# Cross-attention: sums of four heads in four quarters of the columns; products with the inverse sums in odd steps only, six slots of weighed values

### What is the reference?

```python
def _L0_xattn_ref(q, k, v):          # k and v are both ctx
    qh = q.reshape(b * h, d // h, m)     # 32 heads x 64 x 512
    kh = k.reshape(b * h, d // h, -1)
    vh = v.reshape(b * h, c // h, -1)
    qk = jnp.einsum('bdm,bdn->bmn', qh, kh) * scale
    sm = jax.nn.softmax(qk, axis=-1)
    ret = jnp.einsum('bmn,bcn->bcm', sm, vh)
    return ret.reshape(b, c, m)
...
x = x + _L0_attn_ref(_layernorm(x), Wq, Wk, Wv, Wo)
x = x + _L0_xattn_ref(_layernorm(x), ctx_2048, ctx_2048)
x = x + _L0_ffn_ref(_layernorm(x), w_gate, w_up, w_down)
```

### Which lines change?

The sums over the partitions are made for four heads at once: each head takes 32 of the 128 columns instead of 64. `total` gets eight slots, placed over memory that an earlier stage has used. One DMA gathers four rows of sums, and the reciprocal covers 32 partitions, every fourth body, an odd one (4q+13). `rden` gets two slots, `y` six. The products with `rden` and the additions to `tok` move from body 2p+13 to 2p+17, and the bodies run to `HEADS_X + 16` instead of `HEADS_X + 12`, so that more of them stand beside feed-forward bodies.

```diff
-        C_LAST, D_LAST, E_LAST = TILES + 3, HEADS_X + 12, TILES + 4
+        C_LAST, D_LAST, E_LAST = TILES + 3, HEADS_X + 16, TILES + 4
 ...
+        def quad_due(i, behind):
+            s = i - behind
+            return s // 4 if s >= 0 and s % 4 == 0 and s < HEADS_X else None
 ...
 # sync, attend_context(i), last part
-                p = pair_due(i, 11)
-                if p is not None:
-                    sp.wait_ge(inv_done, p + 1)
-                    sp.dma_start(scr["inv"][2 * RUNS * p:2 * RUNS * (p + 1), :], inv[:, p % 2, :]).then_inc(inv_out, 16)
-                p = pair_due(i, 12)
-                if p is not None:
-                    sp.wait_ge(inv_out, 16 * (p + 1))
-                    if due(p):
-                        sp.wait_ge(y_done, p)
-                    for a in range(2):
-                        at = RUNS * (2 * p + a)
-                        sp.dma_start(rden[a * H:(a + 1) * H, :], ...).then_inc(rden_in, 16)
+                q = quad_due(i, 13)
+                if q is not None:
+                    sp.wait_ge(inv_done, q + 1)
+                    sp.dma_start(scr["inv"][4 * RUNS * q:4 * RUNS * (q + 1), :], inv[:, q % 2, :]).then_inc(inv_out, 16)
+                q = quad_due(i, 14)
+                if q is not None:
+                    sp.wait_ge(inv_out, 16 * (q + 1))
+                    for p in (2 * q, 2 * q + 1):
+                        if due(p - 1):
+                            sp.wait_ge(y_done, p - 1)
+                        for a in range(2):
+                            at = RUNS * (2 * p + a)
+                            sp.dma_start(rden[a * H:(a + 1) * H, p % 2, :], ...).then_inc(rden_in[p % 2], 16)
 ...
 # gpsimd
-                p = pair_due(i, 13)
+                p = pair_due(i, 17)
                 if p is not None:
                     pool.wait_ge(y_done, p + 1)
-                    nc.gpsimd.tensor_tensor(tok[:, p, :], y[:, p % UNROLL, :], tok[:, p, :], ALU.add).then_inc(x2_done, 1)
+                    nc.gpsimd.tensor_tensor(tok[:, p, :], y[:, p % YSLOTS, :], tok[:, p, :], ALU.add).then_inc(x2_done, 1)
 ...
 # scalar
-                    for a in range(2):
-                        act.dma_start(few[a * RUNS:(a + 1) * RUNS, p % 2, :],
-                                      den[a * H:a * H + 1, :].rearrange("o (r c) -> o r c", r=RUNS)).then_inc(few_in, 16)
+                    act.dma_start(few[:, q % 2, :], den[0:3 * PART + 1:PART, :].rearrange("a (r c) -> a r c", r=RUNS)).then_inc(few_in, 16)
 ...
 # vector
-                p = pair_due(i, 10)
-                if p is not None:
-                    dve.wait_ge(few_in, 32 * (p + 1))
-                    nc.vector.reciprocal(inv[:, p % 2, :], few[:, p % 2, :]).then_inc(inv_done, 1)
+                q = quad_due(i, 13)
+                if q is not None:
+                    dve.wait_ge(few_in, 16 * (q + 1))
+                    nc.vector.reciprocal(inv[:, q % 2, :], few[:, q % 2, :]).then_inc(inv_done, 1)
                 ...
-                p = pair_due(i, 13)
+                p = pair_due(i, 17)
                 if p is not None:
-                    dve.wait_ge(rden_in, 32 * (p + 1))
+                    dve.wait_ge(rden_in[p % 2], 32 * (p // 2 + 1))
                     dve.wait_ge(y_kept, p + 1)
-                    nc.vector.tensor_tensor(y[:, p % UNROLL, :], y[:, p % UNROLL, :], rden[:], ALU.mult).then_inc(y_done, 1)
+                    nc.vector.tensor_tensor(y[:, p % YSLOTS, :], y[:, p % YSLOTS, :], rden[:, p % 2, :], ALU.mult).then_inc(y_done, 1)
 ...
 # tensor
-                for a in range(2):
-                    last = nc.tensor.matmul(p2_bank("sum", p)[a * H:(a + 1) * H, :], keep["ones64"][:], total[:, 2 * (p % 2) + a, :], start=True, stop=True)
+                for a in range(4):
+                    last = nc.tensor.matmul(p2_bank("sum", q)[a * PART:(a + 1) * PART, :], keep["ones64"][:, 0:PART], total[:, (4 * q + a) % TSLOTS, :],
+                                            start=True, stop=True)
 ...
-                p = pair_due(i, 8)
-                if p is not None and p < LATE_SUMS:
-                    sum_probs(p)
+                q = quad_due(i, 10)
+                if q is not None and q < QUADS - 1:
+                    sum_probs(q)
```

More of the change, by code:

```diff
@@ L896, in rest_of_layer @@
     HEADS_X = BATCH * XHEADS
-    PAIRS = HEADS_X // 2
+    PAIRS, QUADS = HEADS_X // 2, HEADS_X // 4
+    PART = P // 4
     SCALE = float(XROWS) ** -0.5
     BANKS = 3
-    PSLOTS, QSLOTS, LSLOTS = 5, 4, 3
+    PSLOTS, QSLOTS, LSLOTS, YSLOTS, TSLOTS = 5, 4, 3, 6, 8
     NB = FF // 512
@@ L920, in rest_of_layer @@
         vt = m.sb("vt", [P, UNROLL, KD, H])
-        halves = m.sb("halves", [P, 2, DIM]); total = m.sb("total", [P, UNROLL, DIM])
+        halves = m.sb("halves", [P, 2, DIM]); total = over("total", [P, TSLOTS, DIM], nc.sbuf_top)
         mx = m.sb("mx", [P, 2, H // 2]); mt = m.sb("mt", [P, 2, H // 2])
-        den = m.sb("den", [P, DIM]); few = m.sb("few", [2 * RUNS, 2, H]); inv = m.sb("inv", [2 * RUNS, 2, H])
-        rden = m.sb("rden", [P, DIM]); y = m.sb("y", [P, UNROLL, DIM])
+        den = m.sb("den", [P, DIM]); few = m.sb("few", [4 * RUNS, 2, H]); inv = m.sb("inv", [4 * RUNS, 2, H])
+        rden = m.sb("rden", [P, 2, DIM]); y = m.sb("y", [P, YSLOTS, DIM])
         stats = m.sb("stats", [P, 2, 6]); mv = m.sb("mv", [P, 2, 2]); rstd = m.sb("rstd", [P, 2]); shift = m.sb("shift", [P, 2]); veps = m.sb("veps", [P, 2])
@@ L958, in rest_of_layer @@
         first_total, second_total = m.sem("first_total"), m.sem("second_total")
-        few_in, inv_done, inv_out, rden_in = (m.sem(s) for s in ("few_in", "inv_done", "inv_out", "rden_in"))
+        few_in, inv_done, inv_out, rden_in = m.sem("few_in"), m.sem("inv_done"), m.sem("inv_out"), m.sems("rden_in", 2)
         y_kept, y_done, x2_done = m.sem("y_kept"), m.sem("y_done"), m.sem("x2_done")
@@ L1002, in rest_of_layer @@
                     p2_use["s", i - 4, n] = len(p2_use)
-            if i >= 8 and i % 2 == 0 and (i - 8) // 2 < PAIRS:
-                p2_use["sum", (i - 8) // 2] = len(p2_use)
+            if i >= 10 and (i - 10) % 4 == 0 and (i - 10) // 4 < QUADS:
+                p2_use["sum", (i - 10) // 4] = len(p2_use)
         P1_USES, P2_USES = len(p1_use), p2_use["s", HEADS_X - 1, STEP - 1] + 1
-        LATE_SUMS, LAST_SUM_BODY = PAIRS - 2, E_FIRST + 2
+        LAST_SUM_BODY = E_FIRST + 2
         def p1_bank(*key):
@@ L1011, in p2_bank @@
         def p2_bank(*key):
-            return p2[SBANKS - 1] if key[0] == "sum" and key[1] >= LATE_SUMS else p2[p2_use[key] % SBANKS]
+            return p2[SBANKS - 1] if key == ("sum", QUADS - 1) else p2[p2_use[key] % SBANKS]
         def pair_due(i, behind):
@@ L1093, in attend_context @@
                                  ).then_inc(vt_in[p % 2], 16)
-                p = pair_due(i, 11)
-                if p is not None:
-                    sp.wait_ge(inv_done, p + 1)
-                    sp.dma_start(scr["inv"][2 * RUNS * p:2 * RUNS * (p + 1), :], inv[:, p % 2, :]).then_inc(inv_out, 16)
-                p = pair_due(i, 12)
-                if p is not None:
-                    sp.wait_ge(inv_out, 16 * (p + 1))
-                    if due(p):
-                        sp.wait_ge(y_done, p)
-                    for a in range(2):
-                        at = RUNS * (2 * p + a)
-                        sp.dma_start(rden[a * H:(a + 1) * H, :], scr["inv"][at:at + RUNS, :].rearrange("r c -> (r c)")
-                                     .unsqueeze(0).broadcast_to([H, DIM])).then_inc(rden_in, 16)
+                q = quad_due(i, 13)
[10 more added lines that the diff above has]
+                            at = RUNS * (2 * p + a)
+                            sp.dma_start(rden[a * H:(a + 1) * H, p % 2, :], scr["inv"][at:at + RUNS, :].rearrange("r c -> (r c)")
+                                         .unsqueeze(0).broadcast_to([H, DIM])).then_inc(rden_in[p % 2], 16)
             def feed(i):
@@ L1171, in attend_context @@
                             pool.wait_ge(second_total, p)
+                        else:
+                            pool.wait_ge(C["projected"], TILES)
                     else:
                         pool.wait_ge(first_total, p + 1)
-                    slot = 2 * (p % 2) + a
-                    nc.gpsimd.tensor_tensor(halves[:], probs[:, slot, 0:2, :], probs[:, slot, 2:4, :], ALU.add).then_inc(halved, 1)
+                    nc.gpsimd.tensor_tensor(halves[:], probs[:, 2 * (p % 2) + a, 0:2, :], probs[:, 2 * (p % 2) + a, 2:4, :], ALU.add).then_inc(halved, 1)
                     if a == 0:
                         pool.wait_ge(halved, j + 1)
-                        if due(p - 1):
-                            pool.wait_ge(summed, p - 1)
-                        nc.gpsimd.tensor_tensor(total[:, slot, :], halves[:, 0, :], halves[:, 1, :], ALU.add).then_inc(first_total, 1)
-                p = pair_due(i, 13)
+                        if p >= 4:
```

(73 more changed lines are left out.)

### What did one profiled run look like?

How to read it: one execution, slowest core, us unless ns; L and a number is a source line. 1 busy time by engine, 2 the same in 40 slices (tenths; PEclk the granted TensorE clock), 3 DMA queues, 4 the chain that set the end, 5 groups by cost and what they waited for, 6 DMA issues and landing times.

```text
span 789.5 us, 15365 instructions
## 1 busy us (share of the span) xinstructions
PE 758.5 (96%) x4832; PEld 420.6 (53%) x4886; DVE 637.8 (81%) x1905; ACT 491.1 (62%) x844; POOL 423.1 (54%) x459
## 2 busy tenths in 40 slices
PE   8999999999999999998999899999998999999998
PEld 6777544444444444443777555555543455455543
DVE  7676888889888889881589878888977899888883
ACT  4665567667766776676355555555556576567564
POOL 5554489999999700000234367777886444423331
PEclk9999999999999999999899999999999999999999
DMA  8898674444544311200486434444420011000001
GB/s 289 301 385 282 210 186 136 122 132 133 139 128 130 96 54 52 61 18 3 146 284 236 162 108 136 134 136 135 121 70 18 11 42 41 28 15 27 28 26 42
DMA packets 65888, 94.79 MB, mean 120 GB/s; under 512 B 27184, under 2 KB 38576, under 8 KB 64272
## 3 DMA queue, kind: packets, MB, share of 16 engines
q1 hardware_dynamic: 61344, 80.77, 32.5%
q0 software_dynamic: 3952, 12.98, 5.8%
q10 hardware_dynamic: 512, 0.07, 0.1%
HBM read 72.88 MB, written 20.51 MB: 118 GB/s over the span
## 4 chain that ended last, share of the span: by engine, by line
PE 40%; DVE 5%; issue 3%; ACT 2%; POOL 1%; SPq 0%; DMA 0%; ACTq 0%; DVEq 0%; POOLq 0%
PE r_p L1698 12%; PE r_p L1633 7%; PE r_pn L1646 7%; PE r_p L1728 3%; PE r_pn L1728 3%; PE r_p L1605 3%; PE r_p L1661 2%; PE r_p L1712 2%; DVE r_stats L1384 1%; DVE tok L1403 1%; PE r_p L1587 1%; DVE r_xl L1397 1%; ACT r_xn L1235 1%; DVE r_mx L1416 0%; DVE r_h L1500 0%
## 5 line engine op out<-in xcount | busy, mean ns | idle before, releaser
L787 ACT ACTIVATE b_probs<-ab_j 128x512 f32<-128x512 f32 (+1 forms) x352 | 176.7, 560 | 25.5 <-PE ab_j L852 14.6
L148 DVE CUSTOM_DVE_ANT_0 b_junk<-ab_t,mask_qk 128x128 bf16<-128x128 f32 (+2 forms) x243 | 108.7, 485 | 27.0 <-PE ab_t L128 26.7
L852 PE MATMUL ab_j<-qs,ks 98*128 98x512 bf16 (+1 forms) x352 | 121.8, 361 | 2.9 <-DMA qs<-mrow 1.1
L1277 ACT ACTIVATE r_probs<-r_p 128x512 f32<-128x512 f32 x128 | 69.5, 599 | 65.2 <-PE r_p L1633 63.8
L148 DVE CUSTOM_DVE_ANT_0 b_junk<-ab_e,mask_qk 128x256 bf16<-128x256 f32 (+2 forms) x237 | 103.6, 482 | 0.3 <-issue 0.2
L1416 DVE TENSOR_REDUCE r_mx<-r_p 128x1 f32<-128x512 f32 x128 | 82.4, 675 | 22.1 <-PE r_p L1605 21.2
L1175 POOL TENSOR_TENSOR r_halves<-r_probs 128x1024 f32<-128x1024 f32 x32 | 76.6, 2395 | 34.8 <-DVE r_total L1446 24.9
L1327 ACT ACTIVATE r_silu<-r_p,r_cg 128x512 f32<-128x512 f32 x64 | 44.2, 691 | 53.0 <-PE r_p L1698 51.7
L870 PE MATMUL ab_pv<-b_probs,v 128*32 128x512 f32 (+3 forms) x1024 | 75.6, 436 | 0.0
L1202 POOL TENSOR_SCALAR r_h<-r_h,r_fh 128x1024 f32<-128x1024 f32 x32 | 38.0, 1199 | 64.8 <-DVE r_fh L1546 64.8
L128 PE MATMUL ab_e<-ks,qs 96*128 96x128 bf16 (+3 forms) x269 | 64.0, 300 | 5.3 <-DVE mx L148 0.7
(11 more groups left out here) (177 smaller groups left out, 1761.3 us busy)
## 6 DMA issues: line engine op xcount, KB each, us to landing
qs<-q_parts SPq DMA_DIRECT2D x32, 192.0 KB, 3.3
q_parts<-a_parts SPq DMA_DIRECT2D x15, 384.0 KB, 6.1
a_wst<-in_w_gate SPq DMA_DIRECT2D x4, 1024.0 KB, 7.7
a_wst<-in_w_up SPq DMA_DIRECT2D x4, 1024.0 KB, 9.9
a_wst<-in_w_down SPq DMA_DIRECT2D x4, 1024.0 KB, 8.3
qs<-q_parts SPq DMA_DIRECT2D x32, 128.0 KB, 3.2
b_wst<-in_w_gate POOLq DMA_DIRECT2D x16, 256.0 KB, 3.8
b_wst<-in_w_up POOLq DMA_DIRECT2D x16, 256.0 KB, 3.3
```

Source lines behind the costliest of these rows:

```text
L148: best = nc.vector.tensor_tensor_reduce(out=junk[:, 2 * (st.use[i, k] % slots) + n, 0:w], in0=bank[:, c:c + w], in1=keep["mask_qk"][:, SEQ ...
L787: nc.scalar.activation(pblock(j % 2, kb)[:, j0:j0 + nj, c:c + w], p2[(NE * j + n) % BANKS2][:, 0:nj * w].rearrange("p (j c) -> p j c", j=n ...
L852: last = nc.tensor.matmul(bank, ks[0:STACK + 2, s, kb * P:(kb + 1) * P], qs[0:STACK + 2, s, j0:j0 + nj, kb * P + c:kb * P + c + w], start= ...
L1277: nc.scalar.activation(probs[:, 2 * (p % 2) + a, blk, :], p2_bank("s", j, n)[:], ACT.Exp, scale=SCALE).then_inc(p2_used, 1)
```

### How long did it take before?

| what | value |
|---|---|
| median of 3 runs | 792.17 us |
| profiled execution, its own time | 791.34 us |
| span of that profile | 789.5 us |
| granted TensorE clock, mean | 0.994 |
| PE busy | 758.5 us (96%) |
| DVE busy | 637.8 us (81%) |
| ACT busy | 491.1 us (62%) |
| POOL busy | 423.1 us (54%) |

### What happened to the run time?

Change in run time: +1.2%.

| kernel | median, us | lowest to highest | ratio to before, 95% interval |
|---|---|---|---|
| before | 792.16 | 791.83 to 793.11 | |
| after | 801.05 | 799.9 to 802.2 | 1.0125, 1.0101 to 1.0148 |

The change makes the kernel slower by 8.9 us by the medians. The profiled execution of after took 799.9 us, with a span of 798.1 us and a mean granted clock of 0.989 (before 0.994). PE was busy 760.6 us (95%), DVE 636.2 (80%).

The account below looks back on a forecast made before the run. The prediction took TensorE as the bound where the change acts and summed 792.2 - 8.6 + 12.8 = 796.4 us, range 786 to 802, with 0.62 for slower by over 0.2%.

Parts of the forecast that it names:

- the loss: Cross-attention: TensorE waiting for maxima whose DMAs queue behind SyncE's new wait for VectorE's product; +12.8 us.
- the gain: Cross-attention: eight quads at 8.6 us replace 16 pair sums at 17.2 us on TensorE; 8.6 us saved.
- TensorE bounds cross-attention: Where the change acts, TensorE was busy 30.00 of 30.00 us, VectorE 25.56, GpSimd 23.51; sparing TensorE should shorten the kernel.
- Four quarters of the columns run beside each other: Sums of four heads: eight records of 32 columns, 0.133 us each as in self-attention, should cost 1.07 us.
- TensorE is spared 8.6 us: Sums in cross-attention: 16 pairs at 1.08 us, 17.2 us, become eight quads costing 8.6 us; 8.6 us spared.
- VectorE loses small work, and the maxima come half a microsecond earlier: Even bodies: the reciprocal leaves, giving the maxima half a microsecond; VectorE's and ScalarE's lost small work ends nothing.
- TensorE stands idle four times: Bodies 19, 23, 27, 31: maxima start 4.6 us later, TensorE stands about 3.2 us each time, +12.8 us.
- Products and additions that reach deeper into the feed-forward part cost nothing: Feed-forward stage: moved products and additions reach two pairs deeper into it, put at nothing.

### Why was the prediction wrong: the loss was sized right, the gain was not?

The cause of the slower kernel is SyncE's order. It loads the inverse sums of two pairs of heads in one body (the step of all engines for one head); for the second pair it must first wait until VectorE has done a product that stands one body later, and the DMAs of the maxima, which TensorE needs soon, queue behind that wait. With the second pair's load alone put two bodies later (called the repaired kernel here) the change took 788.18 us, 0.9972 of the kernel before as run beside it (790.62 us), in place of 1.0125. The wait costs 1.53%, or 12.1 us, and turns a small gain into a loss. The kernel before with nothing but such a wait added in four bodies took 796.05 us, 5.4 us above before, and its TensorE idled 5.42 us behind the wait.

Step by step:

- **TensorE bounds cross-attention: right for the kernel before, but by less than it looked.** It was busy 30.00 us of 30. Once the sums left every second even body, VectorE was the longer engine in those bodies.
- **Four quarters of the columns run beside each other, so that the sums of four heads (a quad) keep TensorE busy for 1.07 us: right.** The eight records of a quad took 1.07 us. The Trainium skill, page "TensorEngine Tiling (Array Packing)", section "When to Use Tiling", gives fourfold column tiling for an LHS free dimension of 32, here the 32 columns of ones of each head; the trace agrees, since four heads take what two took before (1.08 us).
- **TensorE is spared 8.6 us, all of which shortens the kernel: this is the step that failed.** With the wait out of the way the change gained 0.28%, or 2.2 us. It failed twice. First, the busy time of a pair's sum (1.08 us) was taken for its price. Bodies with and without it differ by 0.85 us, and a quad adds 1.01 us, so that TensorE is spared 0.69 us a quad and not 1.08, or 5.5 us for the eight. Second, of these 0.69 us VectorE kept all but 0.13: four bodies went from 19.69 to 19.56 us. (About 1.5 us of the 2.2 came at the end of the stage, where one pair's sum no longer stands ahead of the feed-forward part: 6.5 us before, 5.1 us repaired.) VectorE's subtraction for the low part of the keys runs beside a GpSimd instruction and ended 0.55 us behind it whether it started 1.37 or 0.97 us behind GpSimd's start. With that subtraction moved ahead of GpSimd's instruction, four bodies took 18.98 to 19.28 us and the kernel 784.02 us, 0.9926 of before, a gain of 5.8 us; the same move in the kernel before gave 1.0005. So of 8.6 us some 3.6 were held back by VectorE and came with that move, and some 2.8 did not come even then; the price of a sum, taken too high, accounts for 8 x (1.08 - 0.69) = 3.1 us.
- **VectorE loses small work, and the maxima come half a microsecond earlier because the reciprocal leaves the even bodies: not borne out.** The subtraction started 0.4 us earlier against GpSimd and took 1.95 us in place of 1.55, to the same distance behind GpSimd's end.
- **TensorE stands idle four times, behind SyncE's waits of bodies 19, 23, 27 and 31, 3.2 us each, 12.8 us in all: right in place and nearly in sum (12.1 us).** The make-up was different, and that the sum came so near is in part luck. At the second of them the maxima's DMAs started 5.5 us late and not 4.6 (the two issues of inverse sums between took 2.0 us, not 1.15), and 2.2 us of that did not reach TensorE, where 1.5 had been allowed. TensorE idled 2.38, 3.30, 2.57 and 2.74 us, 11.0 in all. Behind three of the four the granted clock fell, which the forecast had left out; one such stretch took 4.95 us for what took 3.46 at the full clock. On the other side the stands also covered waits for VectorE, about 0.6 us in each four bodies of the repaired kernel (19.56 against 3 x 4.49 + 5.50 = 18.97).
- **Products and additions that reach deeper into the feed-forward part cost nothing: not contradicted.** From the start of TensorE's first gate matmul there (597.04, 605.76 and 596.29 us) to the start of VectorE's last result it took 189 us before, after, and in the repaired kernel. No run isolated this step.

The miss of the sum lies in one term, the gain: with the gain as measured (2.2 us) and the stands as forecast the sum is 792.2 - 2.2 + 12.8 = 802.8 us, against 801.05 measured; with the forecast gain of 8.6 us it was 796.4.

### What carries over to other kernels?

Where an engine issues DMAs in order, ask of every new wait what stands behind it and whether the event lies in an earlier body of the engine that makes it; splitting one batch of loads in two, so that this wait stood ahead of nothing urgent, was worth 12 us here. Price a removed instruction by the difference between a body with it and one without it, not by its busy time, and then measure the body of the second busiest engine against what is left: at 85% of busy time VectorE looked free, but in every second body it was not. Look at an instruction whose duration differs between two places of the same kernel at the same clock: here the longer ones waited for another engine inside. Moving it was worth at least as much as halving it (784.02 against 787.09 us, with intervals of the ratios that overlap).

### What did the runs show of the hardware?

A VectorE subtraction with two inputs in SBUF took 0.68 us by itself and 1.55 or 1.95 us beside a GpSimd addition of 2.38 us; it ended 0.55 us behind that addition, wherever it had started, and with half the columns 0.28 us behind. Where it met a shorter GpSimd addition (1.29 us), after it had been moved, it took 1.09 us and again ended 0.55 us behind. The wait is mutual: GpSimd's next addition took 1.60 to 1.62 us behind the full subtraction, 1.33 to 1.36 behind the halved one, and 1.28 to 1.29 with none beside it. The Trainium skill, page "GPSIMD Engine Reference", section "Key points", says that GpSimd shares its SBUF interfaces with VectorE and contends with VectorE instructions that have two SBUF inputs. The trace agrees, and shows how it looks from VectorE: as a wait until GpSimd's instruction has ended, inside VectorE's own duration.

Behind four idle times of TensorE of 1.3 to 1.5 us (the kernel before with the wait added) the granted clock stayed at 1.00. Behind those of 2.4 to 3.3 us (four in the changed kernel, one and two in the repaired kernel with the early load put back for one quad or two) it fell in six of seven cases, to means of 0.57 to 0.86 over four microseconds, and once it did not. That one was the shortest of the seven, 2.38 us; whether its length is the reason stays open.
